# A new written-out order, an earlier bias load and other idle fillings in a four-sublayer decoder stack on eight cores

## The chip, the cores and the metric

The kernel runs on all 8 cores of one Trainium2 chip. The batch of 64 sequences is split, 8 sequences of 64 tokens to a core, and no core talks to another. The metric is the device time in microseconds of the slowest core. Names: PE is TensorE, PEld its weight loads, DVE is VectorE, ACT is ScalarE, POOL is GpSimd, SP is SyncE, which here only issues DMAs.

## The reference

`x` is (64, 64, 128), the context `ctx` has the same shape; all is float32. Four sublayers are added to `x`, each with a gate `tanh(g)`:

```python
x = x + tanh(g_xattn[0]) * L0_xattn(ln(x), ctx, ctx)   # 16 heads of 8; q and k l2-normalised per head,
                                                       # attn = scores**2 (no softmax), then @ Wo.T + b
x = x + tanh(g_ffn[0])   * L0_ffn(ln(x))               # fp4(x) @ fp4(w_gate).T, fp4(x) @ fp4(w_up).T,
                                                       # h = silu(gate)*up, fp4(h) @ fp4(w_down).T
x = x + tanh(g_xattn[1]) * L1_xattn(ln(x), ctx, ctx, mask)  # one head of 128, masked softmax
x = x + tanh(g_ffn[1])   * L1_ffn(ln(x))               # 16-head softmax attention, ln, MoE over 8
                                                       # experts with the top 2 weights, ln

def fp4(x):   # blocks of 16 along the last dim
    scale = max(max(abs(xb)) / 6, 1e-12)
    return GRID[searchsorted(MID, abs(xb / scale))] * sign(xb) * scale
```

The feed-forward weights are quantised on the chip as well, and all eight experts are computed for every token.

## The kernel before

A core's 512 tokens are worked in two groups (`g` 0 and 1) of 256 tokens, that is two tiles of 128. Each sublayer is cut into stages, and each stage into steps. A step is written `stage.k:g`; `:2` marks work on weights. A letter tells the sublayer: `a_` first cross-attention, `f_` fp4 feed-forward, `c_` second cross-attention, `s_` self-attention, `e_` and `g_` experts and gate, `w_` weight quantisation, `n1` to `n6` the layernorm statistics, `x1`, `x4`, `x5` the normalised tiles, `r1` to `r6` GpSimd's power -0.5.

Nothing is scheduled by a tool. The table `ORDER` lists, for each engine, the steps in the order in which it executes them; an engine does its list strictly in turn, so a step that waits holds up all steps behind it. Before each step the engine waits (`after`) for the counts of the steps that it needs. A second table, `IDLE`, puts turns of a bf16 product of a zero tile with 256 columns ahead of some of PE's steps (`idle_turns`); they write a free PSUM bank and only keep PE at work. Before, there are 112 of them.

At the start SP issues 13 loads one after another (lines 198 to 210) and ACT five. Among them are `small` (bias columns and gates), `const` (identity and masks), `rows` (eight row vectors, broadcast to all partitions) and `wraw` (the 560 KB of feed-forward weights).

The steps that the prediction follows, in the order of the head:

- `n1`, `r1`, `x1` (L578, L250, L593): layernorm of the input, `xn`; `a_xT` transposes it on PE, `a_q` makes q, `a_k` makes k, `a_v` makes v by 64 columns in 16 instructions
- `a_ssk`, `a_ssq`: sums of squares of k and q per head (products of 8 and 16 columns); `a_rk`, `a_rq` (L666, L670, L701, L704) their reciprocals
- `a_s`, `a_sh`: 64 score products per group; ACT squares them into `A`; `a_vb`, `a_vz` (L675, L683) bring v in shape; `a_av` multiplies; `a_o` (L709) scales; PE's `a_r`, `a_o` add the residual and leave the sum in PSUM, from which `n2` (L578, `st<-ps`) takes the second layernorm's statistics
- `w_q` (L636 to L653, L234, and ACT's Abs into `PT`): fp4 of the weights on DVE, ACT and, for the two products by blocks, POOL, one instruction of 128x1120 each; `w_t` transposes the result
- `f_qx`, `f_qh`: the same eight fp4 steps for activations; `f_gu` the two wide products with `wguT`, `f_u` (L724, L728) silu times up
- the last steps of the middle: `c_s` (L744), `c_e` exponentials, `c_x` (L765), `x4` (L593, `src`), `n5`, `x5` (L612, `xm`). From `e_xT.0:0` on the experts of both groups fill PE.

Of the kernel before, what the change touches and what calls it, by code (L numbers as in the profile page):

```python
# [78 lines left out]
def flamingo_gated_stack(nc, x, ctxT, mask, consts, w0, w0b, small_in, par_in, rows_in, ffn, wdir_in, gw, b2, w1, w2, out):  # L79
# [3 lines left out]
    with ctx:  # L83
# [1241 lines left out]
        a_k.0:0 a_xT.0:0 a_q.0:0 a_ssk.0:0 a_v.0:0 a_k.0:1 a_ssq.0:0 a_s.0:0 a_s.1:0 a_sh.0:0 a_sh.1:0  # L1325
        a_v.0:1 a_xT.0:1 a_av.0:0 a_rqT.0:0 c_k.0:0 a_q.0:1 a_av.1:0 c_v.0:0 a_r.0:0 a_o.0:0 a_ssq.0:1
        w_t.0:2 w_t.1:2 w_t.2:2 f_xT.0:0 c_m.0:0 a_s.1:1 a_ssk.0:1 f_xT.1:0 f_gu.0:0 f_gu.1:0 a_sh.1:1
        a_s.0:1 a_sh.0:1 c_k.0:1 f_r.1:0 a_rqT.0:1 a_av.0:1 a_av.1:1 a_r.0:1 f_r.0:0 a_o.0:1 f_hT.0:0
        c_m.0:1 c_v.0:1 f_dn.0:0 f_hT.1:0 f_dn.1:0 f_xT.0:1 c_xT.0:0 f_xT.1:1 c_s.0:0 f_gu.0:1 f_gu.1:1
# [156 lines left out]
```

## Time and profile before

| | us |
|---|---|
| three runs | 121.75, 122.27, 122.68 |
| median | 122.27 |
| the profiled execution | 121.8 |
| its span (slowest core, core 5) | 120.0 |
| spans of the eight cores | 117.4 to 120.0 |
| busy in core 5: PE, DVE, ACT, POOL | 107.2, 86.5, 60.7, 33.6 |

The span is the time from the first to the last instruction of a core; the execution's own time is 1.8 us more. PE's 107.2 us hold 19.4 us of the zero products of `IDLE`. The granted clock is given as a share of 2.4 GHz: 1.00 is 2.4, 0.50 is 1.2 GHz. In a timeline row the time in brackets is how long the engine sat idle before, and what ended that; several instructions alike are merged, and the second number is then the time that they took up together.

### The profile page before, as it was taken

To read this page: it belongs to the slowest core of one execution; us is meant where nothing else is said; L and a number is where in the kernel's file an instruction comes from. 1 tells how busy PE (TensorE), PEld (TensorE's weight loads), DVE (VectorE), ACT (ScalarE), POOL (GpSimd) and SP (SyncE) were. 2 spreads that over 40 slices of the span, in tenths; PEclk is the share of its full clock that TensorE was granted. 3 is DMA by queue.
4 is the path that set the end of the run, shared out by engine and by line. 5 is a ranking of instruction groups with operands and counts; after the bars stand their busy time and mean duration, and the time that the engine had idled before them with its cause. 6 is when DMAs were issued, how large, how long until landed. Compare 5 with 4: busy or idle time off the path is not lost.

```text
span 120.0 us, 3001 instructions; the slowest of 8 cores (117.4 to 120.0 us)
## 1 busy us (share of the span) xinstructions
PE 107.2 (89%) x1127; PEld 83.8 (70%) x1127; DVE 86.5 (72%) x266; ACT 60.7 (51%) x153; POOL 33.6 (28%) x52
## 2 busy tenths in 40 slices
PE   6759999995999999996998999999999999999930
PEld 4447977784766886474665775759999988989830
DVE  0335598668789996889999988589974647275882
ACT  1525076529859277412925951835873634605500
POOL 1130268648360062315503237300000200001211
PEclk9975555999999999999999999999999999999999
DMA  1699795000000000000000000000000000000101
GB/s 50 157 297 334 192 307 210 25 0 0 5 0 5 5 0 0 0 0 0 5 0 0 0 11 0 0 5 0 0 0 0 5 0 0 0 5 3 31 16 44
DMA packets 3551, 5.14 MB, mean 43 GB/s; under 512 B 1224, under 2 KB 2896, under 8 KB 3280
## 3 DMA queue, kind: packets, MB, share of 16 engines
q1 hardware_dynamic: 2832, 4.42, 12.2%
q10 hardware_dynamic: 704, 0.52, 1.7%
q8 instruction: 9, 0.15, 0.5%
q14 instruction: 6, 0.05, 0.2%
HBM read 4.68 MB, written 0.26 MB: 41 GB/s over the span
## 4 chain that ended last, share of the span: by engine, by line
PE 40%; issue 28%; POOL 15%; DVE 11%; ACT 3%; POOLq 1%; DVEq 0%
PE ps L908 36%; POOL rstd L250 4%; PE ps L915 2%; POOL wraw L234 2%; ACT PT L341 2%; PE ps L1197 1%; DVE src L593 1%; POOL bkf L309 1%; DVE wraw L647 1%; DVE wraw L649 1%; DVE wax L636 1%; POOL mv L242 1%; POOL keep L299 1%; DVE xn L593 1%; POOL hT L314 1%
## 5 line engine op out<-in xcount | busy, mean ns | idle before, releaser
L908 PE MATMUL ps<-zeros 128*128 128x256 bf16 x112 | 19.4, 317 | 1.1 <-POOL zeros L219 1.1
L341 ACT ACTIVATE PT<-ps,small 128x256 f32<-128x256 f32 x32 | 13.3, 467 | 11.1 <-PE ps L908 11.1
L908 PE MATMUL ps<-w_s,PT 128*128 128x128 f32 x128 | 16.5, 277 | 0.0
L908 PE MATMUL ps<-xmT,w_s 128*128 128x256 f32 x64 | 16.4, 384 | 0.0
L908 PEld LDWEIGHTS ps<-w_s,PT 128*128 128x128 f32 x128 | 15.8, 192 | 0.7 <-issue 0.2
L250 POOL TENSOR_TENSOR rstd<-mv,mhalf 128x2 f32<-128x2 f32 x10 | 7.4, 739 | 30.8 <-DVE mv L585 30.3
L908 PEld LDWEIGHTS ps<-zeros 128*128 128x128 bf16 x112 | 12.4, 115 | 4.5 <-POOL zeros L219 1.1
L908 PEld LDWEIGHTS ps<-xmT,w_s 128*128 128x128 f32 x64 | 11.1, 190 | 1.4 <-issue 0.4
L858 DVE SCALAR_TENSOR_TENSOR acc<-ps,wgt,acc 128x128 f32<-128x128 f32 x28 | 8.7, 343 | 2.8 <-PE ps L908 2.6
L257 POOL TENSOR_TENSOR rstd<-mv,mhalf 128x1 f32<-128x1 f32 x4 | 2.3, 572 | 21.2 <-DVE mv L878 21.2
L341 ACT ACTIVATE A<-ps 128x1024 f32<-128x1024 f32 x4 | 4.1, 1024 | 4.4 <-PE ps L908 4.4
L242 POOL TENSOR_SCALAR mv<-mv 128x2 f32<-128x2 f32 x4 | 1.1, 272 | 17.7 <-DVE mv L582 17.7
L341 ACT ACTIVATE xT<-ps 128x256 f32<-128x256 f32 x6 | 2.3, 384 | 7.4 <-PE ps L915 6.9
L908 PE MATMUL ps<-hT,kT 32*64 32x128 f32 x128 | 5.4, 350 | 0.0
L908 PE MATMUL ps<-wguT,xTq 128*128 128x352 f32 x16 | 5.2, 466 | 0.0
L908 PEld LDWEIGHTS ps<-hT,kT 32*64 32x64 f32 x128 | 4.2, 173 | 0.8 <-issue 0.5
L781 DVE TENSOR_TENSOR A<-ps,mx 128x1024 f32<-128x1024 f32 x4 | 4.8, 1208 | 0.0
L777 DVE TENSOR_REDUCE mx<-ps 128x16 f32<-128x1024 f32 x4 | 4.7, 1218 | 0.0
L787 DVE TENSOR_REDUCE sm<-A 128x16 f32<-128x1024 f32 x4 | 4.7, 1212 | 0.0
L341 ACT ACTIVATE hmag<-hh 128x352 f32<-128x352 f32 x4 | 2.0, 494 | 4.4 <-DVE hh L644 4.4
L1197 PE MATMUL ps<-const,A 128*128 128x128 f32 x32 | 4.1, 276 | 0.1
L341 ACT ACTIVATE A<-A 128x1024 f32<-128x1024 f32 x4 | 4.1, 1053 | 0.1
(211 smaller groups left out, 236.4 us busy)
## 6 DMA issues: line engine op xcount, KB each, us to landing
w_s<-in_w SPq DMA_DIRECT2D x2, 1024.0 KB, 13.8
wraw<-in_ffn SPq DMA_DIRECT2D x1, 560.0 KB, 8.2
rows<-in_rows SPq DMA_DIRECT2D x1, 452.0 KB, 12.2
wdir<-in_wdir SPq DMA_DIRECT2D x1, 448.0 KB, 9.0
cT<-in_ctxT ACTq DMA_DIRECT2D x2, 128.0 KB, 4.9
out_dram<-res SPq DMA_DIRECT2D x4, 64.0 KB, 1.6
xin<-in_x SPq DMA_DIRECT2D x1, 128.0 KB, 3.7
w0T<-in_w ACTq DMA_DIRECT2D x1, 128.0 KB, 3.6
```

The lines of the kernel that those rows point to most:

```text
L234: pl.tensor_tensor(by_block, by_block, rep((wrc, wsc)[k][:], 2, BLK), ALU.mult)\
L242: pl.tensor_scalar(mv[:, i - 1, g, :, 1], mv[:, i - 1, g, :, 1], EPS, None, ALU.add)\
L250: pl.tensor_tensor(rstd[:, i - 1, g], mv[:, i - 1, g, :, 1], mhalf[:], ALU.pow)\
L341: act.activation(dst, source, f, **kw).then_inc(done["ScalarE"][g], 1)
L593: last = ve.tensor_scalar(dst[:, g, t, :], source(g, t), mv[:, i - 1, g, t, 0:1], rstd[:, i - 1, g, t:t + 1], ALU.subtract, ALU.mult)
L777: end(g, ve.tensor_reduce(mx4[:, g, t], by_head(g, t), AX.X, ALU.max))
L781: end(g, ve.tensor_tensor(P4[:, g, t].rearrange("p (h s) -> p h s", s=S), by_head(g, t), rep(mx4[:, g, t], 2, S), ALU.subtract))
L787: end(g, ve.tensor_reduce(sm4[:, g, t].rearrange("p (y x j) -> p x y j", x=2, y=2), P4[:, g, t].rearrange("p (x y j s) -> p x y j s", x=2, ...
L858: end(g, ve.scalar_tensor_tensor(out=acc[:, g, t, :], in0=bank(g, y_bank(e), t * P, P), scalar=wgt[:, g, t, e:e + 1], in1=so_far[:, g, t, ...
L908: return pe.matmul(o, l, r, start=start, stop=stop)
L915: last = pe.transpose(dst[:, P * t:P * t + P], source[:, g, t, :], ident)
L1197: last = pe.transpose(ps[g][:, 2 * t * BANK + P * pr:2 * t * BANK + P * pr + P], P4[:, g, t, a:a + P], ident)
```

## The change

1. The bias columns and gates are columns of `const` now; the load of `small` is gone, and all that waited for `ld_small` waits for `ld_const`.
2. The load of `rows` is two loads: the first two rows right behind `wraw`, the other six where it was.
3. POOL's two products over the weights are two instructions of 128x560 each instead of one of 128x1120.
4. `x1` and `x4` are a SCALAR_TENSOR_TENSOR with the rstd column broadcast, instead of a TENSOR_SCALAR.
5. `ORDER` is new for PE, ACT, DVE and POOL, with the same steps. `IDLE` is new: 94 turns in 12 places instead of 112 in 22.

```diff
-        const = sb("const", [C_END])
+        const = sb("const", [C_END + S_END])
-        w0T = sb("w0T", [4, P]); small = sb("small", [S_END]); rows = sb("rows", [R_END])
-        col = small[:, 0:N_COL]
+        w0T = sb("w0T", [4, P]); rows = sb("rows", [R_END])
+        col = const[:, C_END:C_END + N_COL]
...
                 sp.dma_start(xin[:, 0], x_v[:, 0:T, :]).then_inc(ld_x[0], 16)
-                sp.dma_start(small[:], small_in).then_inc(ld_small, 16)
                 sp.dma_start(const[:], consts).then_inc(ld_const, 16)
...
                 sp.dma_start(wraw[:], ffn).then_inc(ld_ffn, 16)
+                sp.dma_start(rows[:, 0:2 * P], wide(rows_in[0:2 * P])).then_inc(ld_bo, 16)
                 sp.dma_start(wdir[:], wdir_in).then_inc(ld_dir, 16)
                 sp.dma_start(msk[:].rearrange("p g t s -> p (g t) s"), m_v).then_inc(ld_m, 16)
-                sp.dma_start(rows[:], wide(rows_in)).then_inc(ld_rows, 16)
+                sp.dma_start(rows[:, 2 * P:R_END], wide(rows_in[2 * P:R_END])).then_inc(ld_rows, 16)
...
-                    pl.tensor_tensor(by_block, by_block, rep((wrc, wsc)[k][:], 2, BLK), ALU.mult)\
+                    scale, half = (wrc, wsc)[k], WB // 2
+                    pl.tensor_tensor(by_block[:, :half], by_block[:, :half], rep(scale[:, :half], 2, BLK), ALU.mult)
+                    pl.tensor_tensor(by_block[:, half:], by_block[:, half:], rep(scale[:, half:], 2, BLK), ALU.mult)\
                         .then_inc(done["GpSimd"][g], 1)
...
-                            last = ve.tensor_scalar(dst[:, g, t, :], source(g, t), mv[:, i - 1, g, t, 0:1],
-                                                    rstd[:, i - 1, g, t:t + 1], ALU.subtract, ALU.mult)
+                            last = ve.scalar_tensor_tensor(out=dst[:, g, t, :], in0=source(g, t),
+                                                           scalar=mv[:, i - 1, g, t, 0:1],
+                                                           in1=rstd[:, i - 1, g, t:t + 1].to_broadcast([P, P]),
+                                                           op0=ALU.subtract, op1=ALU.mult)
...
 IDLE = """
     a_k.0:0 17 0.0
     a_q.0:0 4 0.1
-    a_xT.0:1 19 1.0
...
+    a_ssq.0:0 5 0.1
+    a_s.0:0 5 0.0
+    c_k.0:0 5 1.0
+    w_t.2:2 7 0.0
+    c_av.0:0 6 0.1
+    s_xT.0:0 17 0.0
+    s_k.0:0 4 0.1
+    s_s.0:0 9 0.0
+    f_dn.1:1 10 1.0
+    s_v.0:1 5 1.2
 """
```

The order is shown at three places.

PE in the head, from `a_q.0:0` (`xT,w0T`) to `a_xT.0:1` (`const,xn`). `const,ksq` and `const,qsq` are the sums of squares, `w0T,cT` is v, `cT,w0T` is k of group 1, `hT,kT` the scores, `zeros` the fillings. Before:

```order
L908 MATMUL ps<-xT,w0T 128x256
L908 MATMUL ps<-const,ksq 64x8 x8
L908 MATMUL ps<-w0T,cT 64x64 x8
L908 MATMUL ps<-cT,w0T 128x256
L908 MATMUL ps<-const,qsq 128x16 x2
L908 MATMUL ps<-hT,kT 64x128 x32
L908 MATMUL ps<-w0T,cT 64x64 x8
L908 MATMUL ps<-zeros 128x256 x19
L915 MATMUL ps<-const,xn 128x128 x2
L908 MATMUL ps<-A,vz 32x64 x16
```

and now:

```order
L914 MATMUL ps<-xT,w0T 128x256
L914 MATMUL ps<-cT,w0T 128x256
L914 MATMUL ps<-zeros 128x256 x5
L914 MATMUL ps<-const,qsq 128x16 x2
L914 MATMUL ps<-w0T,cT 64x64 x8
L914 MATMUL ps<-const,ksq 64x8 x8
L914 MATMUL ps<-zeros 128x256 x5
L914 MATMUL ps<-hT,kT 64x128 x32
L914 MATMUL ps<-w0T,cT 64x64 x8
L914 MATMUL ps<-zeros 128x256 x5
L914 MATMUL ps<-cT,wdir 128x256
L921 MATMUL ps<-const,rqx 128x128 x2
```

k of group 1 moved ahead of the sums, the 19 fillings in one place became three times five, and the transposes of group 1's input moved behind group 0's output.

VectorE in the head, behind the two halves of q: `wax`, `wsc`, `wrc` are the weights' block scales, `vb` and `vz` v, `st` and `mv` layernorm statistics. Before:

```order
L578 BN_STATS st<-xin 128x6 x2
L582 BN_AGGR mv<-st 128x2 x2
L666 TENSOR_SCALAR rk<-ps 128x32
L675 TENSOR_TENSOR vb<-ps,par 128x256
L585 TENSOR_SCALAR mv<-mv 128x2
L701 TENSOR_SCALAR rqc<-ps 128x32
L636 TENSOR_REDUCE wax<-wraw 128x70
L638 TENSOR_SCALAR wsc<-wax 128x70
L640 RECIPROCAL wrc<-wsc 128x70
L642 TENSOR_SCALAR wrc<-wrc 128x70
L670 RECIPROCAL rk<-rk 128x32
L683 TENSOR_TENSOR vz<-vb,rk 64x16x2x8
```

and now (the first `vb` is group 0's, the second group 1's):

```order
L642 TENSOR_REDUCE wax<-wraw 128x70
L672 TENSOR_SCALAR rk<-ps 128x32
L644 TENSOR_SCALAR wsc<-wax 128x70
L681 TENSOR_TENSOR vb<-ps,par 128x256
L646 RECIPROCAL wrc<-wsc 128x70
L648 TENSOR_SCALAR wrc<-wrc 128x70
L582 BN_STATS st<-xin 128x6 x2
L676 RECIPROCAL rk<-rk 128x32
L681 TENSOR_TENSOR vb<-ps,par 128x256
L586 BN_AGGR mv<-st 128x2 x2
L710 RECIPROCAL rqc<-rqc 128x32
L589 TENSOR_SCALAR mv<-mv 128x2
```

The weights' scales moved ahead of group 1's statistics, and group 1's `vb` ahead of group 0's `vz`, which follows here.

PE where the feed-forward begins: `const,xn` are the transposes of the two quantised tiles, `hT,kT` scores and `const,ksq` sums of squares of group 1. Before:

```order
L1083 MATMUL ps<-const,xn 128x128
L908 MATMUL ps<-k1T,wq1c 128x256
L908 MATMUL ps<-k1T,bqx 64x64 x4
L908 MATMUL ps<-hT,kT 64x128 x8
L908 MATMUL ps<-const,ksq 64x8 x8
L1083 MATMUL ps<-const,xn 128x128
```

and now:

```order
L1089 MATMUL ps<-const,xn 128x128 x2
L914 MATMUL ps<-hT,kT 64x128 x8
L914 MATMUL ps<-const,ksq 64x8 x8
L914 MATMUL ps<-wguT,xTq 128x352 x4
L914 MATMUL ps<-hT,kT 64x128 x24
```

Both transposes now stand ahead of group 1's scores and sums.

## Rows read from the trace of the kernel before

**Rows 1.** Spans and mean clocks of cores 3 and 5.

```profile
core 3: 117.4 us, clock 0.985
core 5: 120.0 us, clock 0.943
```

**Rows 2.** Timeline, VectorE: start of n2, core 3, then core 5 (start, us, instruction).

```profile
23.66 0.49 DVE L578 BATCH_NORM_STATS2 st<-ps 128x6 f32<-128x128 f32 x2 [1.12 <-PE ps L908]
26.39 0.50 DVE L578 BATCH_NORM_STATS2 st<-ps 128x6 f32<-128x128 f32 x2 [1.01 <-PE ps L908]
```

**Rows 3.** Stretches, core 5: length; busy PE, PEld, DVE, ACT, POOL; clock, DMA, GB/s.

```profile
26.39:75.72 49.33, 44.72 (x534) 31.61 (x533) 43.76 (x140) 28.69 (x80) 18.68 (x30) 1.00 0.01 2
75.72:113.00 37.28, 37.24 (x326) 32.58 (x327) 24.98 (x80) 19.85 (x46) 2.96 (x4) 1.00 0.01 2
```

**Rows 4.** Two stretches of the head, core 5.

```profile
9.00:21.00 12.00, 12.00 (x137) 9.49 (x136) 8.78 (x21) 6.11 (x13) 5.41 (x7) 0.50 0.84 261
21.00:24.00 3.00, 3.00 (x77) 2.24 (x75) 2.02 (x2) 1.75 (x6) 2.07 (x2) 1.00 0.07 25
```

**Rows 5.** Timeline, core 5, 6.1 to 9.7 us.

```profile
6.13 0.95 POOL L227 MEMSET vz<- 128x1024 f32 x1
6.22 1.00 DVE L593 TENSOR_SCALAR xn<-xin,mv,rstd 128x128 f32<-128x128 f32 x2 [0.81 <-POOL rstd L250]
7.28 0.69 PE L915 MATMUL ps<-const,xn 128*128 128x128 f32 x2 [1.69 <-DVE xn L593]
...
8.61 1.06 PE L908 MATMUL ps<-xT,w0T 128*128 128x256 f32 x2
```

**Rows 6.** Timeline, core 5, PE, 10.4 to 16.5 us.

```profile
10.48 1.10 PE L908 MATMUL ps<-w0T,cT 128*64 128x64 f32 x16
11.51 1.22 PE L908 MATMUL ps<-cT,w0T 128*128 128x256 f32 x2
12.52 0.88 PE L908 MATMUL ps<-const,qsq 128*128 128x16 f32 x4
13.33 3.20 PE L908 MATMUL ps<-hT,kT 32*64 32x128 f32 x64
```

**Rows 7.** Core 2: a stretch, then one row of PE's timeline.

```profile
9.00:12.00 3.00, 3.00 (x39) 2.56 (x38) 1.76 (x9) 1.79 (x5) 0.18 (x1) 0.68 1.01 333
...
12.09 1.86 PE L908 MATMUL ps<-hT,kT 32*64 32x128 f32 x64
```

**Rows 8.** Timeline, core 5, 16.0 to 25.4 us.

```profile
16.03 2.10 POOL L234 TENSOR_TENSOR wraw<-wraw,wrc 128x1120 f32<-128x1120 f32 x1 [2.97 <-DVE wrc L642]
16.24 2.16 DVE L683 TENSOR_TENSOR vz<-vb,rk 64x256 f32<-64x256 f32 x1
...
17.51 3.92 PE L908 MATMUL ps<-zeros 128*128 128x256 bf16 x19
...
18.69 0.42 DVE L683 TENSOR_TENSOR vz<-vb,rk 64x256 f32<-64x256 f32 x1
...
20.17 1.52 DVE L647 SCALAR_TENSOR_TENSOR wraw<-PT,wraw 128x1120 f32<-128x1120 f32 x1 [0.42 <-ACT PT L341]
...
21.73 1.32 DVE L649 SCALAR_TENSOR_TENSOR wraw<-PT,wraw 128x1120 f32<-128x1120 f32 x1
...
24.46 0.93 DVE L689 TENSOR_SCALAR hT<-qT,const 128x256 f32<-128x256 f32 x1
```

**Rows 9.** Groups of instructions (busy us, mean ns, idle), and the constants' load (us to landing).

```profile
L644 DVE SCALAR_TENSOR_TENSOR xn<-xn,xrc 128x128 f32<-128x128 f32 x4 | 1.2, 294 | 0.1
...
const<-in_consts SPq DMA_DIRECT2D x1, 114.0 KB, 5.3
```

**Rows 10.** Timeline, core 5, VectorE, three places of the middle.

```profile
34.88 0.52 DVE L724 SCALAR_TENSOR_TENSOR hh<-th,ps 128x352 f32<-128x352 f32 x1 [0.37 <-ACT th L341]
...
48.22 0.28 DVE L744 SCALAR_TENSOR_TENSOR sc<-ps,rstd,keep 128x64 f32<-128x64 f32 x1 [1.26 <-POOL rstd L250]
...
72.29 0.99 DVE L593 TENSOR_SCALAR src<-xs,mv,rstd 128x128 f32<-128x128 f32 x2
```

More of the change, by code:

```diff
@@ L76, in places, with flamingo_gated_stack @@
     return found
-def flamingo_gated_stack(nc, x, ctxT, mask, consts, w0, w0b, small_in, par_in, rows_in, ffn, wdir_in, gw, b2, w1, w2, out):
+def flamingo_gated_stack(nc, x, ctxT, mask, consts, w0, w0b, par_in, rows_in, ffn, wdir_in, gw, b2, w1, w2, out):
     x_v, m_v, o_v = (ap.rearrange("(t p) d -> p t d", p=P) for ap in (x, mask, out))
@@ L262, in scaled @@
                     if k == 0:
+                        pl.wait_ge(ld_bo, 16)
+                        after(pl, "ScalarE", "gates", WEIGHTS)
+                    if k in (2, 4):
                         pl.wait_ge(ld_rows, 16)
-                        after(pl, "ScalarE", "gates", WEIGHTS)
                     if k == 4:
@@ L343, in gates @@
                 def gates(g, k):
-                    act.wait_ge(ld_small, 16)
-                    copy(g, tg[:], small[:, S_GATE:S_END], ACT.Tanh)
+                    act.wait_ge(ld_const, 16)
+                    copy(g, tg[:], const[:, C_END + S_GATE:C_END + S_END], ACT.Tanh)
                 def ready(g, k):
@@ L1324 @@
     "TensorE": """
[L1325 to L1329, printed above, removed]
@@ new lines @@
+        a_k.0:0 a_xT.0:0 a_q.0:0 a_k.0:1 a_ssq.0:0 a_v.0:0 a_ssk.0:0 a_s.0:0 a_s.1:0 a_sh.0:0 a_sh.1:0
+        a_v.0:1 c_k.0:0 a_rqT.0:0 a_av.0:0 a_av.1:0 a_xT.0:1 a_q.0:1 a_r.0:0 a_o.0:0 c_v.0:0 c_m.0:0
+        a_ssq.0:1 w_t.0:2 w_t.1:2 w_t.2:2 f_xT.0:0 f_xT.1:0 a_s.1:1 a_ssk.0:1 f_gu.0:0 f_gu.1:0 a_sh.1:1
+        a_s.0:1 a_sh.0:1 f_r.0:0 c_k.0:1 a_r.0:1 a_rqT.0:1 a_av.0:1 a_av.1:1 c_v.0:1 f_r.1:0 a_o.0:1
+        f_hT.0:0 f_dn.0:0 f_hT.1:0 f_dn.1:0 c_xT.0:0 f_xT.1:1 c_m.0:1 c_s.0:0 f_gu.1:1 f_xT.0:1 c_pT.0:0
@@ new lines @@
+        c_av.0:0 f_gu.0:1 s_xT.0:0 f_r.1:1 s_k.0:0 s_q.0:0 s_v.0:0 s_s.0:0 s_s.1:0 s_sh.0:0 s_sh.1:0
+        f_r.0:1 f_hT.0:1 f_hT.1:1 f_dn.0:1 f_dn.1:1 c_xT.0:1 s_t.0:0 c_s.0:1 s_t.1:0 c_pT.0:1 s_av.0:0
+        c_av.0:1 s_rT.0:0 s_av.1:0 s_b.0:0 s_o.0:0 s_xT.0:1 s_v.0:1 s_k.0:1 e_xT.0:0 s_q.0:1 g_b.0:0
+        g_l.0:0 e_h.0:0 e_h.1:0 e_h.3:0 s_s.1:1 s_s.0:1 s_sh.1:1 s_sh.0:1 e_h.2:0 g_t.0:0 e_h.5:0
+        e_h.4:0 e_y.0:0 e_h.6:0 e_y.1:0 e_h.9:0 e_h.7:0 e_h.8:0 s_t.0:1 s_t.1:1 e_y.2:0 s_av.0:1
@@ L1376 @@
     "GpSimd": """
-        r1.0:0 cleared.0:2 r1.0:1 cleared.1:2 w_q.0:2 mask.0:0 scaled.0:2 a_xb.0:0 mask.0:1 w_q.1:2
-        r2.0:0 r2.1:0 mask.1:0 cleared.2:2 mask.1:1 scaled.4:2 c_f.0:0 a_xb.0:1 scaled.3:2 scaled.1:2
-        r2.0:1 r2.1:1 c_f.1:0 r3.0:0 r3.1:0 c_f.0:1 c_xb.0:0 r4.0:0 c_f.1:1 s_sb.0:0 s_k.2:0 scaled.2:2
-        r3.0:1 r3.1:1 c_xb.0:1 e_xb.0:1 r4.0:1 e_xb.0:0 s_sb.0:1 r5.0:0 s_k.2:1 r5.0:1 r6.1:0 r6.0:0
+        cleared.0:2 r1.0:0 cleared.1:2 scaled.0:2 w_q.0:2 r1.0:1 cleared.2:2 a_xb.0:0 w_q.1:2 a_xb.0:1
@@ L1381 @@
+        r2.0:0 r2.1:0 scaled.4:2 scaled.3:2 mask.0:0 mask.1:0 c_f.0:0 scaled.2:2 mask.0:1 c_f.1:0
+        scaled.1:2 mask.1:1 r2.0:1 r2.1:1 c_xb.0:0 r3.0:0 r3.1:0 c_f.0:1 c_f.1:1 r4.0:0 s_sb.0:0 s_k.2:0
+        r3.0:1 r3.1:1 c_xb.0:1 r4.0:1 s_sb.0:1 r5.0:0 s_k.2:1 e_xb.0:0 e_xb.0:1 r5.0:1 r6.0:0 r6.1:0
         r6.0:1 r6.1:1""",
@@ L1449 @@
     shared = {
-        "consts": shape_constants(),
-        "w0": side_by_side(a[L0 + "Wk_w"].T, a[L0 + "Wq_w"].T),
-        "w0b": side_by_side(a[L0 + "Wv_w"].T, a[L0 + "Wo_w"].T),
-        "small": np.concatenate([
+        "consts": np.concatenate([
+            shape_constants(),
             np.stack([a[L0 + "Wq_b"], a[L0 + "Wk_b"], a[X1 + "bq"], a[X1 + "bk"], a[F1 + "bq"], a[F1 + "bk"], a[F1 + "bv"],
```

116 lines of the change are left out of this document (47 added, 69 removed).

## The prediction

> **What bounds the kernel now.** I read the cores' spans first, then the stretches of time, then the head instruction by instruction. Spans go from 117.4 us in core 3 to 120.0 us in core 5, and the mean clocks differ, 0.985 and 0.943 [rows 1]. The whole difference arises early. The first statistics of the second layernorm (step n2 of group 0, BATCH_NORM_STATS2 on PSUM) start at 23.66 in core 3 and at 26.39 in core 5 [rows 2]; span less that start is 93.7 and 93.6 us. So what lies behind n2 is rigid, and the slowest core is the one that comes to n2 last. Behind it lie two stretches [rows 3]: up to 75.72 VectorE is busy 43.76 of 49.33 us, which leaves 5.57 us of waits; from 75.72 to 113 PE is busy 37.24 of 37.28 us, with real work.
>
> Ahead of n2 PE's clock decides. Core 5 shows 0.50 from 9 to 21 us and 1.00 behind that [rows 4]. PE had stood idle for 1.69 us before, waiting for the normalised input xn [rows 5]. At the low level of 1.2 GHz the 64 score products take 3.20 us; core 2, whose clock was already back up, does them in 1.86 [rows 6, 7]. In core 5 the clock rose near the end of 19 fillings in a row, 3.92 us from 17.51 on, to 21.43; but those fillings also kept PE from the attention output, since the vz it needed was there at 19.11 (18.69 and 0.42) [rows 8].
>
> **The change part by part.** All against core 5, 120.0 us span and 121.8 us time.
>
> *Loads.* The biases join the constants, so SP issues one DMA less and asks for the constants earlier by that issue; they took 5.3 us to land [rows 9], and 13.5 KB more is in them. kT's activation now waits for them, but stands behind xT's copy, which needs them anyway. xn was the later one: two TENSOR_SCALARs took 1.00 us under GpSimd's 0.95 us clearing of vz, which now lies ahead of the rsqrt, in idle time; a SCALAR_TENSOR_TENSOR of this shape takes 0.294 [rows 5, 9]. xn ends near 6.8, PE starts at 7.0 instead of 7.28: **-0.3**. The rows' load is cut in two, so that SP issues one load more in front of wdir and the mask; the gain of the first part and this loss cancel for them, and both are read only behind the score products, past 16.5 us. Nothing, unless a landing slips by microseconds.
>
> *PE's first order.* Now: from xT's start to q's 1.33 (7.28 to 8.61), q 1.0, k of group 1 1.01 (11.51 to 12.52), five fillings at 0.206 (3.92/19) 1.03, then the square sums 0.88 [rows 5, 6, 8]. They end at 12.25 where core 5 had 13.40, so VectorE's chain to the weights' factor, and with it GpSimd's product, comes about 0.9 earlier but for rk, vb and the wait for k's sums put into it, some 0.6 to 0.9: the product starts between 15.1 and 16.0, instead of 16.03, and takes 2.10 us [rows 8].
>
> *The new gate.* vb of group 1 is now in front of VectorE's aggregate, rq, both vz, xn, and it needs v of group 1, behind the scores on PE. With the low clock throughout, PE goes on from 12.25 by v 1.03 (10.48 to 11.51), k's sums about 0.95, five fillings 1.03, the scores 3.2 and v again 1.1: 19.5 [rows 6]. With the high one the scores take 1.86 [rows 7] and I halve the rest, with a little over: 16.5. Behind it on VectorE: twice vz 0.42 and twice xn 0.29 [rows 8, 9] make 1.4, and vb, aggregate, reciprocal and eps, four small ones, are put at 1.2: 2.6. ScalarE's PT for the weights ends about then. Then the two weight steps 1.52 and 1.32 with oT, as vz 0.42, between them, and the head of q, 0.35 to 0.93 [rows 8], make 3.6 to 4.2. n2 comes at 25.7 (low) or 22.7 (high); if the clock rises half way, 24.2. Before: 26.39. Which? Where core 5 had sixteen products of 8 columns behind q and stayed low, there now stand k and five fillings of 256 columns, and it was behind fillings that core 5 rose; core 2 rose between 9 and 12 us even with the old order (0.68 in that stretch, [rows 7]). So I expect a rise before 14 us in most cores; but the slowest of eight counts, and I take 24.3, just past the half way case: **-2.1**. Bounds -4.0 and -0.1 (all low and the 0.58 collision below).
>
> *Halves.* vz took 2.16 us behind GpSimd's product and 0.42 alone; the head of q of group 1 took 0.93 behind the second [rows 8]. In the new order vz comes after the product, so only the second can be hit. No row shows two GpSimd products back to back, so whether VectorE gets in between is bounded by 0 and 0.58. I take 0, since q's head can start before GpSimd has the signal. The Trainium skill (SBUF — State Buffer, section "Who interferes with whom") has a VectorE instruction with two SBUF inputs contend with a GpSimd instruction that reads SBUF, and the loser blocked for the whole instruction. By that rule the trace agrees: 2.16 is what was left of the 2.10 us product and vz's own time. By it the new xn and src, which read two SBUF operands, can still be blocked by a GpSimd product, though not by a clearing.
>
> *Middle.* The steps between n2 and the last xm are the same but for vb, and their order differs. (a) The k sums of group 1 now stand on PE behind both transposes of xn: VectorE, which had its sums before the block steps ended, now waits behind them for a transpose, 16 score products and the sums, about 1.6 us, and has 0.42 of vb less to do; part of the rest is hidden by the wait for th that goes. So I put hh at n2 + 9.15 instead of 34.88 - 26.39 = 8.49 [rows 2, 10]: **+0.65**. (b) The 1.26 us wait before sc [rows 10] gets two steps of 0.29 put in, while c_m of group 1, eight wide and narrow products, now precedes the scores on PE: **-0.3**. (c) Near the end one of ScalarE's two copies of PT, 128x1024, now precedes the exponentials of group 1: **+0.6** at xs; (d) src of group 1 took 0.99 beside GpSimd's xb, now elsewhere, against 0.6: **-0.4** [rows 10]. Together +0.5 (estimate; bounds -1.5, about a quarter of the 5.57 us of waits, and +1.5).
>
> *Tail.* The set of PE instructions from 75.72 on is the same and PE is full: 0.
>
> Sum: 120.0 - 2.1 + 0.5 = 118.4 us of span; with the 1.8 us around it 120.2. The profiled run lies 0.47 under the median of 122.27, so that I put the median at **120.4**.
>
> **The rivals.**
> *All cores rise early.* n2 at 22.7, 120.0 - 3.7 + 0.5 + 1.8 = 118.6. For it: core 2's clock rose even with the old order. Against: eight cores must do it. Chance 0.14.
>
> *The clock stays low to 21 us somewhere.* n2 at 25.7: 120.0 - 0.7 + 0.5 + 1.8 = 121.6, or 122.1 by the median. For it: core 5's PE worked from 7.28 on and did not rise for 13 us. Chance 0.22. No real change.
>
> *Slower: the fillings that raised the clock are missed.* The 19 in front of xT of group 1 are gone, and five stand in their place. If the low level lasts past 21 us, the work there doubles: the weight transposes, the q, k and sums of group 1 and the eight wide wguT products, about 4 us of PE on the path, some 3 of them uncovered. Then 120.0 - 0.7 + 0.5 + 3.0 + 1.8 = 124.6. It decides where 0.50 reaches beyond 24 us in any core. Against: the seven and five fillings left, and that PE is nearly full there. Chance 0.13.
>
> *Second halves block too.* If GpSimd starts its second product ahead of q's head, and takes the port again before VectorE has it, q's head costs 0.93 as before instead of 0.35, so n2 and all behind it come 0.6 later: 121.0. The rule of the Trainium skill's SBUF page named above leads here. Chance 0.08.
>
> **How the numbers follow.** My forecast has 0.43, and its own spread by the middle's bounds (2.0 under the +0.5, 1.0 over it) is 118.4 to 121.4. Under 1% (1.2 us) a measurement of this kernel can't tell a change. Faster: 0.43 less 0.05, 0.14, 0.06 of the halves, 0.02 of the low-clock case: 0.60. Slower: 0.13 and 0.02 of the low-clock case with the middle at its upper bound: 0.15. Rest 0.25. The range reaches from 118.5 (all high) to 122.8 (low clock with the middle half way to its upper bound), leaving out the slower rival and a few per cent below.
>
> **What would show it.** xT's first product at 7.0 or earlier; square sums ended by 12.3; granted clock 1.00 before 14 us in most cores; VectorE idle before vb of group 1; n2 between 22.7 and 25.7 and span less n2 at 94.1 (93.6 and the 0.5). About 1.6 us idle ahead of rk of group 1. vz at 0.42 each. src at 0.3 each. I am wrong if span less n2 moves by more than 1.5, if any core shows 0.50 behind 24 us, or if n2 isn't earlier in the slowest core.

## The result, and the profile after

The changed kernel takes 123.45 us (median of 5 runs, 122.67 to 123.54); the kernel before, on the same chip, 122.04 (5 runs, 121.75 to 122.68). The ratio is 1.0093, with an interval of 1.0049 to 1.0137: about 0.9% slower. The forecast was 120.4, with a range of 118.5 to 122.8, so the time lies outside it on the slow side. The profiled execution took 123.45 us. Here and below a ratio is this kernel's time over that of the kernel before on the same chip, its interval is for 95%, and it leaves out executions in a slower state of the chip, which the medians and the ranges of times still hold.

Spans of four of the eight cores, changed kernel ([rows 1] has two of before):

```profile
core 0: 120.6 us, clock 0.966
core 1: 121.6 us, clock 0.954
core 6: 117.9 us, clock 0.988
core 7: 120.7 us, clock 0.966
```

Start of n2 on VectorE, core 1 and then core 6 of the changed kernel, which answer to [rows 2]; columns: start, length, instruction, idle time before it:

```profile
26.27 0.48 DVE L582 BATCH_NORM_STATS2 st<-ps 128x6 f32<-128x128 f32 x2
23.67 0.48 DVE L582 BATCH_NORM_STATS2 st<-ps 128x6 f32<-128x128 f32 x2
```

The slowest core comes to n2 at 26.27, as late as core 5 did before (26.39), where 24.3 was expected; and span less n2 is 95.3 in core 1 and 94.2 in core 6, where 93.6 stood before and 94.1 was expected. Core 6 comes near the forecast, though by luck, as is shown further on. What went wrong stands in the timeline of PE and VectorE, core 1:

```profile
13.40 1.87 PE L914 MATMUL ps<-hT,kT 32*64 32x128 f32 x64
...
17.78 0.91 PE L914 MATMUL ps<-A,vz 128*32 128x64 f32 x49
...
21.51 0.65 PE L914 MATMUL ps<-A,vz 128*32 128x64 f32 x15 [2.82 <-issue]
...
22.22 0.42 DVE L715 TENSOR_TENSOR oT<-ps,rqT 128x256 f32<-128x256 f32 x1 [2.63 <-PE ps L914]
...
23.26 1.22 PE L914 MATMUL ps<-xT,w0T 128*128 128x256 f32 x2 [0.47 <-ACT xT L345]
...
25.02 1.32 DVE L695 TENSOR_SCALAR hT<-qT,const 128x256 f32<-128x256 f32 x1 [1.15 <-ACT qT L345]
```

PE is in the middle of one stage, the 64 products of A by vz. Everything that they wait for is there; it does 49 of them, stands still for 2.82 us, and does the other 15. The reason is given as "issue", which says only that no semaphore explains it. The same halt after the same 49 products stands in all eight cores, of 3.10, 2.82, 3.10, 1.24, 2.82, 3.10, 2.00 and 2.83 us (cores 0 to 7). The kernel before has it in no core; its second half of these products, 32 of them, runs in one piece, here in core 5:

```profile
23.40 0.65 PE L908 MATMUL ps<-A,vz 128*32 128x64 f32 x32
```

The halt also stands on the path: the chain of waits of core 1 has it as a piece of its own.

```profile
17.85 0.84 PE ps L914 x49
18.69 2.82 issue
21.51 0.65 PE ps L914 x15
```

The second half of the damage stands in the table of stretches of core 1 (length; busy time of PE, PEld, DVE, ACT, POOL; granted clock, DMA share, GB/s), and core 6 last:

```profile
15.00:18.00 3.00, 2.58 (x53) 1.78 (x49) 1.95 (x9) 3.00 (x4) 2.90 (x4) 1.00 0.95 259
18.00:21.00 3.00, 0.69 (x49) 0.58 (x38) 1.59 (x3) 1.44 (x5) 2.18 (x2) 1.00 0.63 238
21.00:24.00 3.00, 2.01 (x19) 1.35 (x19) 1.66 (x2) 0.38 (x1) 0.04 (x1) 0.59 0.01 5
24.00:27.00 3.00, 3.00 (x12) 2.51 (x11) 1.94 (x5) 1.71 (x6) 2.92 (x3) 0.50 0.02 5
27.00:30.00 3.00, 3.00 (x23) 2.21 (x21) 1.20 (x9) 2.00 (x6) 0.95 (x2) 0.77 0.00 0
...
24.00:27.00 3.00, 2.07 (x19) 1.44 (x19) 1.86 (x12) 2.50 (x8) 2.35 (x4) 1.00 0.00 0
```

The clock had been up at 1.00 since 12 us in core 1, as hoped. After the halt it falls to 0.50 until 27 us and more. In core 6 it stays at 1.00 all the way, though its halt was 2.00 us; in the other seven it falls. From oT to n2 core 1 takes 4.05 us (22.22 to 26.27), core 6 takes 2.95 (20.72 to 23.67).

Where do the missing instructions come from? The DMA part of the trace lists a queue of its own for them. Core 1 of the changed kernel, 19 to 20 us (packets, MB, share of 16 engines), the data queue and the queue of instructions:

```profile
q1 hardware_dynamic: 40, 0.25, 66.3%
q8 instruction: 1, 0.02, 5.9%
```

One packet of 0.02 MB moves there, beside 40 of data. Narrower stretches place this packet at 17.6 to 19.1 us in the eight cores, and in every core PE goes on 2.3 to 2.9 us behind its start (core 1: 19.0 and 21.51; core 4: 17.6 and 19.89; core 5: 19.1 and 21.61). Data fill the DMA engines up to that time (a share of 0.95 from 15 to 18 us in core 1): SP has asked at 8.98 and 10.07 us for w1 and w2, 1 MB each, which no one reads before 76 us.

### The profile page after: what moved, and what is told of

Read it like the earlier page. It is cut to its first block, busy times and chain, and to the rows that moved or that the text cites. A ratio compares the mean times of both kernels' runs of the same rounds, so it can differ in the third digit from the quotient of the medians.

```text
span 121.6 us, 2966 instructions; the slowest of 8 cores (117.9 to 121.6 us)
## 1 busy us (share of the span) xinstructions
PE 104.6 (86%) x1109; PEld 81.6 (67%) x1109; DVE 83.2 (68%) x266; ACT 60.5 (50%) x153; POOL 33.4 (27%) x54
## 4 chain that ended last, share of the span: by engine, by line
PE 66%; issue 15%; ACT 5%; POOL 4%; DVE 4%; DMA 3%; ACTq 1%; POOLq 0%; DVEq 0%
PE ps L914 59%; DMA xin<-in_x 3%; PE ps L921 2%; POOL rstd L252 2%; ACT A L345 2%; PE ps L1203 1%; POOL hT L318 1%; DVE st L582 1%; PE ps L932 1%; ACT hqT L479 1%; ACTq L191 1%; POOL xhb L288 1%; PE ps L1107 1%; PE ps L1089 1%; DVE src L597 1%
## 5 line engine op out<-in xcount | busy, mean ns | idle before, releaser
L345 ACT ACTIVATE PT<-ps,const 128x256 f32<-128x256 f32 x32 | 13.2, 467 | 11.4 <-PE ps L914 11.4
L914 PE MATMUL ps<-xmT,w_s 128*128 128x256 f32 x64 | 16.9, 387 | 0.0
L914 PE MATMUL ps<-zeros 128*128 128x256 bf16 x94 | 14.5, 306 | 1.1 <-POOL zeros L219 1.1
L914 PEld LDWEIGHTS ps<-zeros 128*128 128x128 bf16 x94 | 10.0, 110 | 3.7 <-POOL zeros L219 1.1
L914 PE MATMUL ps<-A,vz 128*32 128x64 f32 x128 | 2.7, 231 | 2.8 <-issue 2.8
L914 PE MATMUL ps<-wdT,hqT 128*128 128x128 f32 (+1 forms) x24 | 3.6, 287 | 1.6 <-ACT hqT L345 1.6
L695 DVE TENSOR_SCALAR hT<-qT,const 128x256 f32<-128x256 f32 x4 | 2.3, 592 | 3.9 <-ACT qT L345 3.9
L345 ACT ACTIVATE th<-ps 128x352 f32<-128x352 f32 x4 | 1.9, 464 | 5.7 <-PE ps L914 5.7
L914 PEld LDWEIGHTS ps<-wdT,hqT 128*128 128x128 f32 (+1 forms) x24 | 3.0, 190 | 2.3 <-ACT hqT L345 2.3
```

Source lines behind the costliest of these rows:

```text
L345: act.activation(dst, source, f, **kw).then_inc(done["ScalarE"][g], 1)
L695: end(g, ve.tensor_scalar(hT[:, g, :, j, :], source[:, g].rearrange("p (b s) -> p b s", s=S), headmask[:, j:j + 1], None, ALU.mult))
L914: return pe.matmul(o, l, r, start=start, stop=stop)
```

## The experiments

**Theory S (supply).** PE takes its program in blocks; in the head the block that it needs next stands behind the data of w1 and w2. The new tables bring PE to the end of its block at 18.7 us, ahead of the next block. The kernel before reached the same count, its 213th product, only behind its 19 fillings, at 20.2 us in core 3 and 23.5 in core 5, when the block was there (its packet had moved at 16.3 and 18.0). **Rival O (order):** the halt or the loss lies in the new order itself, whatever is loaded. **Rival C (clock):** the loss is the low clock, since the fillings are gone.

*Late w1 and w2.*

```diff
+                after(sp, "TensorE", "a_o", 0, 0)
                 sp.dma_start(w1_s[:], w1).then_inc(ld_w1, 16)
```

> The changed kernel, with SP's two big loads (w1 and w2, needed only near 76 us) issued after PE's attention output of group 0 instead of in the head. Theory S (supply): PE's standstill of 1.2 to 3.1 us inside the A-by-vz products, which no semaphore explains, is PE waiting for its next block of instructions, and that block queues behind the data of these loads. Then the standstill is gone or under 0.5 us in all cores, oT starts near 19.5 instead of 22.2 in the slowest core, the granted clock keeps 1.00 behind 21 us, and the time falls from 123.4 by 2.8 and a little for the clock to 120 to 120.8. Rival O (order): the standstill has another cause, which does not depend on these loads; it stays, and the time is 123.4 within 0.5. Rival L: it goes, but a later block is then late behind the delayed loads: about 122.5.

Measured: 118.16 us, ratio 0.9665 [0.9628, 0.9703], which is 4% below the changed kernel's ratio, and 2 us less than the 120 to 120.8 expected. The halt is gone in all eight cores. This is PE's timeline in core 3, then the DMA rows of that core from 14 to 15 us: the block is the only packet there.

```profile
17.24 1.10 PE L915 MATMUL ps<-A,vz 128*32 128x64 f32 x64
18.27 0.44 PE L922 MATMUL ps<-const,xn 128*128 128x128 f32 x2
```

```profile
DMA packets 1, 0.02 MB, mean 16 GB/s; under 512 B 0, under 2 KB 0, under 8 KB 0
...
q8 instruction: 1, 0.02, 8.6%
```

All 64 products run in one piece. The block's packet moves at 13.3 to 14.8 us in the eight cores, some 4 us earlier than in the changed kernel, though PE was equally far in both (the scores start at 11.9 to 13.4 and at 11.8 to 13.4 us). n2 starts at 20.0 to 21.6 in six cores; the two others lost their clock, which the last experiment takes up. The gain of over 5 us is more than the 2.8 of the halt: the clock is kept too. Rival O falls, and so does the rival of a later block that is late instead (122.5).

*The same in the kernel before.*

> The kernel before with the same delay of w1 and w2. It shows no unexplained standstill of PE, since 19 fillings held PE until 21.4 us. Theory S: its instructions were on time anyway or the lateness hid under the fillings, so 122.0 within 0.4. If the big loads cost the head by anything else (landings of constants, masks, rows), both this kernel and the changed one gain, this one to about 121.3.

Measured: 122.19 us, ratio 1.0001 [0.9979, 1.0023]. The packet moves at 12.9 to 14.8 us here too, where it was 16.3 to 18.0, so the delay brings the block forward in this kernel as well. It is worth nothing where PE isn't early.

*Five fillings fewer.*

```diff
-    c_k.0:0 5 1.0
```

> The changed kernel without the five fillings ahead of kT1 of group 0 (10 instructions of PE less ahead of the A-by-vz products). Theory S with a boundary by instruction count: PE halts after 54 of the 64 products instead of 49, and resumes at the same time as before, near 20 to 21.5 us, so the time stays at 123.4 within 0.5. If the halt belongs to the place in the program or to data, it is again behind 49 products. Rival F (fillings keep the clock): the clock falls earlier and the time is 124 or more. If the fillings themselves are on the path, up to 1.0 less: 122.4.

Measured: 123.32 us, ratio 1.0105 [1.0062, 1.0148]. PE's timeline, core 1:

```profile
18.47 1.72 PE L914 MATMUL ps<-A,vz 128*32 128x64 f32 x54
21.68 0.58 PE L914 MATMUL ps<-A,vz 128*32 128x64 f32 x10 [1.49 <-issue]
```

Now 54 products are done and 10 are left, in all eight cores (1.5 to 3.6 us of halt). Five fillings are five weight loads and five products less, and the halt moved by exactly five pairs. So it belongs to a count of instructions, not to a place in the work, a datum or a semaphore. PE goes on at 20.5 to 21.8 us, 19.9 to 21.6 in the changed kernel, and the time stays with it.

*The changed kernel with the old tables.*

> The changed kernel with the order and the fillings of the kernel before: what is left of the change are the joined constants, the rows in two loads, GpSimd's halves and the normalisations by SCALAR_TENSOR_TENSOR. Theory S: no standstill, n2 of group 0 in the slowest core near 26, 121.5 to 122.2: the loss belongs to the new order. Rival: the loads or the halves carry the loss, then 123 or more with the old order too.

Measured: 121.11 us over only four runs that spread widely (118.87, 120.33, 121.89 and 129.19), ratio 0.9792 [0.9697, 0.9886], which rests on the first two. The halt is absent in seven cores and 0.28 us in one, core 1, which came to the place at 20.4 us, 2.0 behind its packet (18.4); the others came there 2.4 us or more behind theirs. The order of stages is another one here, and yet it falls behind 212 products from the start, where the changed kernel has 213:

```profile
20.67 0.54 PE L914 MATMUL ps<-A,vz 128*32 128x64 f32 x24 [0.28 <-issue]
```

So loads, halves and SCALAR_TENSOR_TENSOR are no loss; the loss sits in what the new tables do. Whether those three are a gain, and of what size, is open: with the old tables and late w1 and w2,

> The changed kernel with the old order and fillings and with w1 and w2 asked for late. Theory S: the old tables met no missing instructions, so the delay gives nothing: 121.1 within 0.6, as with the old tables alone; the new head is then worth about 3 us once its supply holds (118.16 against this). Rival: the big loads cost the head something else, and this kernel comes to 119 to 120.

the ratio was 0.9969 [0.9946, 0.9992] over ten runs (121.74 us). The two intervals don't meet, and the record has no reason for that but the two runs behind the first. The second is the firmer number, and against it the new tables are worth about 3%, once instructions come in time. Its slowest core, 6, shows where they gain, in its stretches: the low level from 9 to 21 us, as in [rows 4].

```profile
12.00:15.00 3.00, 3.00 (x53) 2.76 (x52) 2.33 (x7) 0.00 (x0) 0.85 (x2) 0.50 0.26 81
15.00:18.00 3.00, 3.00 (x45) 2.29 (x38) 2.90 (x6) 2.65 (x6) 2.37 (x2) 0.50 0.00 0
18.00:21.00 3.00, 3.00 (x16) 2.13 (x15) 2.32 (x5) 1.56 (x3) 2.67 (x4) 0.50 0.00 0
```

But the four cores of that run that show 1.00 up to 24 us (0, 3, 4 and 7) have spans of 115.6 to 117.1 us, and the six that do with the new tables and late w1 and w2 have 114.8 to 116.3. So much of the 3% comes from fewer cores that lose the clock, and less of it from a shorter way.

*Only w2 late.*

> The changed kernel with w2 alone asked for late, w1 (1 MB) in the head as it was. Theory S by amount: the queue that the block of instructions stands behind is half as long, so the block lands between 14.5 us (both late) and 19 us (none late), and PE's standstill in the A-by-vz products is gone or under 1 us: 118.2 to 120.5. Rival: what counts is that any of the big loads is in front of the block when it is asked for; then the standstill stays at 1.2 to 3 us and the time at 123.

Measured: 121.66 us over four runs, ratio 0.9837 [0.9642, 1.0032]. The block's packet moves at 14.6 to 18.1 us, in between, and six of eight cores halt, for 0.36 to 2.03 us (core 1 has the longest), where under 1 us was expected of all; three are over it:

```profile
19.06 0.43 PE L915 MATMUL ps<-A,vz 128*32 128x64 f32 x15 [2.03 <-issue]
```

The packets and halts say that the amount of data counts, and that 1 MB less is not enough for every core. The time is too loose to say anything.

*The kernel before without its 19 fillings.*

> The kernel before without the 19 fillings ahead of xT of group 1; the big loads as they were. Theory S: PE comes to the same instruction count at about 19 us instead of behind 20.1 and meets the missing block: a standstill without a releaser of 1 to 2.5 us, 38 instructions later in the program than in the kernel before's own count, so inside q, v or the attention output; the time is 122.2 to 124. Rival C (clock alone): no standstill, but 0.50 stays for longer in the cores that start low: 123 to 124.5. If neither holds, the fillings were on the path: 121.

Measured: 123.07 us, ratio 1.0088 [1.0057, 1.0118]. The halt that theory S expected did not come: PE waits for xn, 2.2 to 4.2 us in the eight cores and 4.00 in core 5, and by then is late enough for its block. Rival C is right about this kernel. Core 5, the stretches:

```profile
15.00:18.00 3.00, 0.12 (x5) 0.00 (x0) 2.91 (x5) 2.02 (x6) 2.56 (x2) 1.00 0.97 304
18.00:21.00 3.00, 1.88 (x35) 1.38 (x36) 2.53 (x4) 1.83 (x3) 2.67 (x4) 0.56 0.56 208
21.00:24.00 3.00, 3.00 (x38) 2.09 (x37) 1.33 (x2) 2.15 (x7) 2.07 (x2) 0.50 0.02 8
```

PE starts these stretches at 1.00, idles, and has 0.50 until 24 us. In core 5 the A-by-vz products start at 19.74 instead of 21.58 us, and n2 still comes at 26.96 instead of 26.39: from these products to n2 it is 7.22 us, at the low clock, where it was 4.81, and that takes more than the 1.8 us that leaving out the fillings gave.

*Whole products on GpSimd.*

```diff
-                    pl.tensor_tensor(by_block[:, :half], by_block[:, :half], rep(scale[:, :half], 2, BLK), ALU.mult)
-                    pl.tensor_tensor(by_block[:, half:], by_block[:, half:], rep(scale[:, half:], 2, BLK), ALU.mult)\
+                    pl.tensor_tensor(by_block, by_block, rep(scale[:], 2, BLK), ALU.mult)\
```

> The changed kernel with late w1 and w2 and GpSimd's weight products whole (one of 128x1120 each, 2.10 us, instead of two of 1.14). My forecast for the halves was nothing: then 118.2 within 0.3. If GpSimd's second half blocks q's head a second time, as its 1.32 us in the changed kernel suggests, whole products cost the same or less: 117.9 to 118.2. If the halves let VectorE in between, whole products cost up to 0.9: 119.0.

Measured: ratio 0.9690 [0.9646, 0.9735], against 0.9665 [0.9628, 0.9703] with halves; the median was 119.39 us, over runs from 117.72 to 122.21. The times show no difference. The traces do, in some cores. The head of q takes 0.34 us in six cores of each kernel, where it starts ahead of GpSimd's product. In the two cores of each that lost their clock it starts with the product or behind it: 1.98 and 2.02 us with whole products, 1.28 and 1.21 with halves. Core 1 with whole products, then core 2 with halves:

```profile
22.28 1.98 DVE L695 TENSOR_SCALAR hT<-qT,const 128x256 f32<-128x256 f32 x1 [0.35 <-ACT qT L345]
22.53 1.28 DVE L696 TENSOR_SCALAR hT<-qT,const 128x256 f32<-128x256 f32 x1
```

n2 follows q's head there, 1.6 us behind PE's attention output with whole products and 0.8 to 0.9 with halves. So a half lets VectorE in earlier, and the halves are worth some 0.7 us in a core that is late, and nothing in one that is early.

*The middle.* Three experiments are on the stretch from n2 to the first xm: 48.6 to 48.8 us before, 49.2 to 50.3 in the changed kernel and 49.7 with late w1 and w2 (49.2 in its two late cores).

> The changed kernel with w1 and w2 asked for late (as in the run with late big loads), the new order and fillings up to n2 of group 0, and behind it the order and fillings of the kernel before. The stretch from n2 to the first xm took 48.6 to 48.8 us in the kernel before and 48.75 to 49.05 in the changed one with the old tables, but 49.2 to 50.2 with the new tables. Theory M (the new middle costs 0.5 to 1.3 by its order): the stretch is 48.9, n2 comes at 20.5 to 21.5, and the time is 117.3 to 117.6, some 0.7 under the 118.16 with the new middle. Rival: the longer stretch follows from the earlier n2 (data or GpSimd not ready), then it is 49.7 here too and the time 118.2 within 0.3.

Measured: 121.63 us over ten runs, ratio 0.9944 [0.9915, 0.9973]; the stretch is 49.8 to 53.5. At my seam VectorE waited 1.39 us for an xn that ScalarE makes in another order, and PE 1.45 us for a copy of ScalarE's. Core 3, the stretches:

```profile
26.00:29.00 3.00, 1.55 (x8) 1.13 (x6) 2.06 (x10) 1.32 (x6) 1.90 (x4) 0.73 0.98 287
29.00:32.00 3.00, 3.00 (x36) 2.31 (x36) 1.48 (x6) 1.97 (x7) 1.99 (x4) 0.50 0.42 178
```

PE is busy for 1.55 of 3 us, and then runs at 0.50. This run says nothing about the old middle; it shows once more a low clock behind idle time of PE. With the seam later:

> As the first hybrid (late w1 and w2, new head, old order behind it), but the seam lies later: VectorE goes over to the old order only behind the block steps of xn (qx) of group 0, ScalarE behind the first xTq copy; PE's and GpSimd's seams stay. In the first hybrid VectorE waited 1.4 us for a normalised xn that ScalarE made in another order, and PE ran at a granted clock of 0.54 from 29 to 32 us; the stretch n2 to xm was 52.5 instead of 48.9. Theory: these two went together and the 1.4 us wait is gone here, so the stretch is 49 to 50 and the time 117.3 to 118.4. Rival: PE's clock falls again because the seven and nine small fillings of either table do not meet here, and the stretch is above 51.5: 120.5 or more.

Measured: ratio 0.9749 [0.9632, 0.9867] over four runs (119.75 us); the clock is 1.00 in core 3 from 26 to 32 us, and the stretch from n2 to xm 49.9. The seam was the fault, as supposed, but a kernel with a seam brings nothing against 49.7. The uncut old tables do better: with them, late w1 and w2 or not, the stretch is 48.8 to 49.1 us in all cores, also in those that reach n2 as early as 21.5 to 22.0. So it is the new middle that costs, and not the early n2; the hybrids could not show it.

```diff
-        f_xT.0:0 f_xT.1:0 a_s.1:1 a_ssk.0:1 f_gu.0:0 f_gu.1:0
+        f_xT.0:0 f_xT.1:0 f_gu.0:0 a_s.1:1 a_ssk.0:1 f_gu.1:0
...
-        a_rk.0:1 a_rk.1:1 a_rq.1:1 a_vz.1:1 a_vz.0:1 f_u.0:0 f_u.1:0
+        a_rq.1:1 f_u.0:0 f_u.1:0 a_rk.0:1 a_rk.1:1 a_vz.0:1 a_vz.1:1
```

> The changed kernel with late w1 and w2, and one edit in the middle: on PE the first half of the gate and up products of group 0 goes straight behind both transposes of xn, ahead of the 16 scores and the k sums of group 1 (two stages of 0.67 and 0.64 us); on VectorE the first hh pair of group 0 goes ahead of rk, rq and vz of group 1. In the run with late loads hh started 9.48 us after n2, in the kernel before 8.49, and the whole stretch n2 to xm was 49.7 against 48.6. Theory M1 (my term (a): the k sums ahead of the gate products hold back hh): hh at n2 + 8.6, the stretch 48.9 to 49.2, the time 117.4 to 117.7 in the fast cores, 0.5 to 0.8 under the run without the edit. Rival M2 (hh is late since VectorE works on both tiles of xn in turn, and is the bound behind it anyway): hh comes 0.9 earlier but the stretch stays 49.7 and the time 118.2.

Measured: ratio 0.9728 [0.9643, 0.9812] over four runs (119.63 us). hh starts at n2 + 8.57 (29.85 less 21.28, core 0), as the first theory wanted, and the stretch is 49.9 to 50.4, not shorter. The start of hh alone doesn't set the stretch, as rival M2 has it.

*More fillings ahead of the scores.* In the profiled run with late w1 and w2 two cores were at 118 us, the others at 115 to 116. PE and then the stretches, core 2:

```profile
12.75 2.55 PE L915 MATMUL ps<-hT,kT 32*64 32x128 f32 x52 [1.42 <-DVE rk L673]
```

```profile
9.00:12.00 3.00, 2.31 (x41) 1.94 (x41) 1.01 (x2) 1.13 (x4) 0.40 (x1) 1.00 0.97 283
12.00:15.00 3.00, 2.25 (x52) 2.16 (x56) 2.41 (x9) 0.00 (x0) 1.33 (x3) 0.57 0.21 69
15.00:18.00 3.00, 3.00 (x42) 2.30 (x35) 0.97 (x6) 2.06 (x3) 1.17 (x3) 0.50 0.00 0
```

```diff
-    a_s.0:0 5 0.0
+    a_s.0:0 9 0.0
```

> The changed kernel with late w1 and w2, and nine fillings instead of five ahead of the scores of group 0. In the profiled run with late loads two cores (2 and 6) came to 118 us where the others had 115 to 116: PE had idled 1.42 and 1.09 us ahead of the scores (for VectorE's rk), and the granted clock fell from 1.00 to 0.50 in the next 3 us and more; cores with 0.76 us idle or less kept 1.00. Theory C (an idle stretch of PE above about 0.8 us there costs the clock): four more fillings (4 x 0.14 us) shorten it to 0.5 to 0.9, cores at 118 become rare, no core shows 0.50 in 12 to 18 us, spans 115 to 116.6 with up to 0.5 lost in cores that had no idle time; ratio to before 0.962 to 0.968, and the spread of the times under 1 us. Rival: the clock falls in some cores whatever PE does, then two cores of 118 again, and the ratio is 0.967 to 0.975.

Measured: 118.25 us over five runs, 117.84 to 118.64, ratio 0.9671 [0.9645, 0.9696]. Idle time ahead of the scores is 0.41 us at most, the granted clock is 1.00 from 6 to 24 us in all eight cores, and the spans are 115.0 to 116.0. Core 2, the same stretch as above:

```profile
12.00:15.00 3.00, 3.00 (x87) 2.50 (x85) 1.91 (x8) 0.92 (x1) 1.62 (x2) 1.00 0.23 70
```

The median is that of five fillings, but of six runs with five fillings two took 119.5 and 120.2 us, of these five none over 118.7. That is what theory C expects, but five and six runs on two chips are few to call it shown, and its mark of 0.8 us is no sharp one, as the gaps listed at the end show. Both kernels with the new tables and late w1 and w2 beat the kernel before by 3.3% and the changed one by some 4%.

## Why the prediction was wrong

*The step that failed* is "The new gate": it put nothing for the supply of PE's instructions, and that was 1.24 to 3.10 us in each core, 2.82 in the slowest. It let PE go on from the scores to A by vz as soon as its inputs were there, and priced only data, clock and semaphores. A halt for instructions was not among the terms, the bounds or the rivals, and the trace of before had no row of such a halt. It did have the count: PE came to the 213th product at 20.2 us at the earliest, only since 19 fillings came first. I counted these fillings as a delay that goes (true) and as what raises the clock (true), but not as the time in which the next block came. The step also had the clock rise and stay up, and the halt took it away again: core 1 has 0.50 from 24 to 27 us, and the path from oT to n2, 2.04 us with the clock kept (core 3 with late w1 and w2, 18.98 to 21.02), took 4.05.

*The rest of that step.* Without the halt n2 would have come at 20.0 to 21.6 (late w1 and w2), where my all-high case had 22.7. In core 3 of that run v of group 1 ended at 15.35 us, where the high case had 16.5 (I had taken the low-clock durations for all that stands ahead of 12.25); the small steps with vz and xn then took 2.47 (2.6 said), to 17.82, and the two weight steps with oT and q's head 3.2 (3.6 said), to 21.02. That the clock is up before 14 us in most cores was right: from 12 to 14 us it is 1.00 in all but core 3 (0.61).

*The sum.* 118.4 us was forecast for the span of the slowest core. n2 came 1.97 later than 24.3. The stretch behind it took 50.26 instead of 49.1, 1.1 to 1.2 more, in a core whose clock was 0.50 to 27 us; and the tail 0.1 more: 121.6. Two of its signs of being wrong came: span less n2 moved by 1.7 (95.3 against 93.6), and 0.50 stands behind 24 us; n2 of the slowest core was earlier by 0.1 only. Two small slips of the sum change nothing: the bound of -4.0 is 3.7 by its own n2 (26.39 less 22.7), and 120.2 with 0.47 on it is 120.7, not 120.4.

*Luck in core 6.* Its n2 at 23.67 is near the 24.3, since a halt of 2.00 us and a head that is faster than I said cancel out. Its stretch of 49.17 (72.84 less 23.67) looks like the +0.5 for the middle, but there n2 waits for q's head, held by GpSimd (1.00 us), and starts 0.6 us behind PE's attention output, where core 5 of the kernel before starts it at once. The attention output and the first xm, core 6 and then core 5 of before:

```profile
22.47 0.61 PE L914 MATMUL ps<-wo,oT 128*128 128x128 f32 x4
72.84 0.61 DVE L618 SCALAR_TENSOR_TENSOR xm<-xg,rstd,rows 128x128 f32<-128x128 f32 x2 [0.37 <-POOL rstd L252]
...
25.75 0.61 PE L908 MATMUL ps<-wo,oT 128*128 128x128 f32 x4
75.05 0.61 DVE L612 SCALAR_TENSOR_TENSOR xm<-xg,rstd,rows 128x128 f32<-128x128 f32 x2 [0.37 <-POOL rstd L250]
```

From the end of PE's output to xm it is 49.76 us against 48.69. The term of the middle was mis-sized: 1.1, where +0.5 stood.

*The parts of the middle.* VectorE in core 6, with start, length and idle time, against [rows 10]:

```profile
30.77 0.19 DVE L672 TENSOR_SCALAR rk<-ps 128x32 f32<-128x32 f32 x1 [1.60 <-PE ps L914]
...
32.63 0.52 DVE L730 SCALAR_TENSOR_TENSOR hh<-th,ps 128x352 f32<-128x352 f32 x1 [0.17 <-ACT th L345]
...
45.49 0.48 DVE L750 SCALAR_TENSOR_TENSOR sc<-ps,rstd,keep 128x64 f32<-128x64 f32 x2 [0.35 <-POOL rstd L252]
```

(a) hh at n2 + 8.96 in core 6 (32.63 less 23.67; forecast 9.15), with 1.60 us idle ahead of rk, as said; counted from PE's output it is 1.0 later than before, where +0.65 stood. (b) The wait ahead of sc fell from 1.26 to 0.35, and from hh to sc it is 12.86 us where it was 13.34: -0.5, where -0.3 was said. (c) and (d) From sc to xm it is 27.35 where it was 26.83: +0.5, where +0.2 was said; of this (d) was as said, src 0.61 for two, so what I had for (c) and the rest is +0.9. That moving the k sums away repairs the middle was shown wrong by the run with the gate products first.

*The rivals.* "Slower: the fillings that raised the clock are missed" gave 124.6 and decided at 0.50 behind 24 us. That sign came: all cores but 6 and 4 show 0.50 to 0.62 in 24 to 26 us; and the time lies between the range's end and 124.6. Its cause was another one: the clock had risen without the fillings and fell with the halt, in all cores but core 6 (core 4 shows 0.50 from 21 to 24 us and is back soon after; core 3 was low from 12 to 18 us already). As a mechanism it is real, as the kernel before without its 19 fillings shows (+0.9%). "Second halves block too": q's head took 1.32 us in core 1, starting at 25.02 under GpSimd's first half and ending only behind the second. The Trainium skill (SBUF — State Buffer, section "Who interferes with whom") lets the loser wait for a whole instruction; this row is even longer than one half of 1.14. But n2 started at 26.27, and PE's attention output ended at 26.18, so it cost 0.1 us at most in core 1. In core 6 it cost 0.6, as above, and that is the collision of 0.58 which I had put at 0; in the late cores with late w1 and w2 it cost 0.8 to 0.9.

*Loads.* xT's first product was at 7.22 in core 1 and 6.3 to 7.2 elsewhere (7.0 said, [rows 5] has 7.28), the square sums ended at 11.70 (12.3 said), vz took 0.86 for two (0.42 each said).

The Trainium skill (Runtime: NRT & Kernel Launch, section "Instruction fetch mechanics") says that an engine's sequencer fetches its program in blocks of 16 KiB through a DMA queue of its own, one block ahead, and that the cost of crossing into the next is mostly hidden. The packets of queue q8 (0.02 MB) and the halt that moves with the count agree with the first part; the second holds for the kernel before and not for this one, with 1.2 to 3.1 us in each core.

## What to carry to other kernels

Ahead of making an engine earlier, look at the instruction queue's packets beside its own count of instructions: a halt "issue" of microseconds inside a uniform run of products, in all cores behind the same product, was missing code here, and the test is to take a few instructions out ahead of it and see it move by as many. Data that is needed late shouldn't be asked for in the head, even where the queues seem to have room and no transfer of data is late. Measure a change of order once with such a block out of the way: the same tables were 0.9% slower with it and 3.3% faster without. Where a stretch of time is compared between two kernels, see what its first instruction waited for: from n2 the middle seemed 0.5 us longer, from PE's output it is 1.1.
